# Attention's weights split once in the experts' stage and kept in DRAM; value rows split from PSUM

## The diff under test

In the experts' stage every round also loads one row block of attention's weights (128 x 1280: q, k and v, output, repacked by the host into one array), ScalarE copies its high part, VectorE subtracts the low part, and both are stored to DRAM, for 16 rounds. In attention the high and low parts are loaded straight into the tiles that TensorE reads, q and output weights into two halves, with no split. ScalarE copies keys and the values' high part out of PSUM (two copies of 128 columns for one of 256), VectorE subtracts the values' low part from PSUM, and a PSUM bank that held k and v is free again only after that. The last row tile's transpose of the next sequence is done at unit 10 of the third group and not at unit 0 of the fourth; the normalised rows have two buffers, not four, and are made at units 5, 7, 8, 9.

```diff
@@ -45,6 +45,7 @@
 REP = QH // KVH
 QK_EPS = 1e-6
 MASKED = -1e30
+ATT = 2 * REP * DH + 2 * DH
 
 LE, RANK = 8, 64
 KR = LE * RANK // P
...
@@ -999,6 +1000,10 @@
         h_hi = sb("h_hi", [P, MF * P], F32R)
         h_lo = sb("h_lo", [P, MF * P], F32R)
         yo = sb("yo", [P, 2, D])
+
+        a_raw = sb("a_raw", [P, ATT]) if also else None
+        a_hi = sb("a_hi", [P, ATT], F32R) if also else None
+        a_lo = sb("a_lo", [P, ATT], F32R) if also else None
         ps = ctx.enter_context(nc.psum_tensor(f"e{first}_ps", [P, 8, 512], F32))
         idx_ld = [sem(f"idx_ld{i}") for i in range(2)]
...
@@ -1069,14 +1075,27 @@
                     after(eng, lo_ready[j], e)
                     part(e)
 
+            def store_part(i):
+                eng.wait_ge(a_lo_ready, i + 1)
+                eng.dma_start(dr["w_hi"][i], a_hi[:, :].bitcast(F32)).then_inc(a_stored, 16)
+                eng.dma_start(dr["w_lo"][i], a_lo[:, :].bitcast(F32)).then_inc(a_stored, 16)
+
             with if_reached(eng):
 
                 eng.wait_ge(prep, 2)
                 load_expert(0, 0, 0)
                 load_expert(1, 1, 0)
+                if also:
+                    eng.dma_start(a_raw[:, :], io["w_att"][0]).then_inc(a_ld, 16)
                 with eng.Fori(1, ROUNDS) as i:
                     for q in range(2):
                         load_expert(i * 2 + q, q, i)
+                    if also:
+                        store_part(i - 1)
+                        eng.dma_start(a_raw[:, :], io["w_att"][i]).then_inc(a_ld, 16)
+                if also:
+                    store_part(ROUNDS - 1)
+                    eng.wait_ge(a_stored, 32 * ROUNDS)
 
         @block.gpsimd
         def _(eng):
@@ -1160,6 +1179,10 @@
                     if not (end and n // count == 1):
                         for j in split_at(n):
                             split(j, e + 1, (n // count + 1) % 2)
+                    if also and n == count - 1:
+                        eng.wait_ge(a_ld, i * 16 + 16)
+                        after(eng, a_stored, i * 32)
+                        eng.activation(a_hi[:, :], a_raw[:, :], ACT.Copy).then_inc(a_hi_ready, 1)
 
             with if_reached(eng):
                 for j in range(3):
@@ -1212,6 +1235,10 @@
                     if not (end and n // count == 1):
                         for j in split_at(n):
                             split(j, e + 1, (n // count + 1) % 2)
+                    if also and n == count - 1:
+                        eng.wait_ge(a_hi_ready, i + 1)
+                        eng.tensor_tensor(a_lo[:, :], a_raw[:, :], a_hi[:, :].bitcast(F32), ALU.subtract)\
+                           .then_inc(a_lo_ready, 1)
 
             with if_reached(eng):
 
@@ -1317,14 +1344,13 @@
                 5: [(TAKE_Q, 1)], 6: [(TURN_Q, 0)], 7: [(TAKE_Q, 2), (TURN_Q, 1)], 8: [(TURN_Q, 2)],
                 9: [(TAKE_Q, 3)], 10: [(TURN_Q, 3)]}
 
-        ROWS_AT = {(KVH - 2, 6): 0, (KVH - 2, 8): 1, (KVH - 2, 10): 2, (KVH - 1, 0): 3}
+        ROWS_AT = {(KVH - 2, 6): 0, (KVH - 2, 8): 1, (KVH - 2, 9): 2, (KVH - 2, 10): 3}
         AFTER_TURN = (0, 1, 2, 3, 6, 8)
         START = [(TURN_X, t) for t in range(TPS)] + [(TAKE_KV, t) for t in range(TPS)] +\
                 [j for s in range(2, NU) for j in PLAN.get(s, [])]
 
         def plan(g, s, end):
-            rows = [(TURN_X, ROWS_AT[g, s])] if (g, s) in ROWS_AT and not end else []
-            return (rows if g == KVH - 1 else []) + PLAN.get(s, []) + ([] if g == KVH - 1 else rows)
+            return PLAN.get(s, []) + ([(TURN_X, ROWS_AT[g, s])] if (g, s) in ROWS_AT and not end else [])
 
         ORDER = [[j for s in range(NU) for j in plan(g, s, False)] for g in range(KVH)]
         JOBS_B = sum(len(o) for o in ORDER)
@@ -1334,7 +1360,7 @@
 
             if g == 0 and isinstance(b, int) and b == 0:
                 return START.index((what, t))
-            during = KVH - 2 if what == TURN_X and t < TPS - 1 else (g - 1) % KVH
+            during = KVH - 2 if what == TURN_X else (g - 1) % KVH
             order = ORDER_END if isinstance(b, int) and b == SEQS - 1 and g > 0 else ORDER
             earlier = len(START) + sum(len(o) for o in ORDER[:during]) + order[during].index((what, t))
             return earlier + (b - 1 if g == 0 else b) * JOBS_B
@@ -1343,8 +1369,7 @@
 
             return 6 + job(b if isinstance(b, int) else 1, g, what, t) % 2
 
-        shapes = ([P, KD, 2 * DH], [P, KD, REP * DH], [P, REP, D])
-        raw = [sb(f"raw{j}", s) for j, s in enumerate(shapes)]
+        shapes = ([P, 1, KD, 2 * DH], [P, 2, KD, REP * DH], [P, 2, REP, D])
         w_hi = [sb(f"w_hi{j}", s, F32R) for j, s in enumerate(shapes)]
         w_lo = [sb(f"w_lo{j}", s, F32R) for j, s in enumerate(shapes)]
...
@@ -1353,21 +1378,20 @@
         st6 = sb("st6", [P, TPS, 6])
         mv = sb("mv", [P, TPS, 2])
         sd = sb("sd", [P, 2, TPS])
-        xn = sb("xn", [P, TPS, D])
+        xn = sb("xn", [P, 2, D])
         x_hi = sb("x_hi", [P, KD, SEQ], F32R)
         x_lo = sb("x_lo", [P, KD, SEQ], F32R)
         gsp = sb("gsp", [P, TILES, TOP_K], U32)
-        kv = sb("kv", [P, TPS, 2 * DH])
+        kr = sb("kr", [P, TPS, DH])
         sqk = sb("sqk", [P, TPS, DH])
-        v_hi = sb("v_hi", [P, 2, TPS, DH], F32R)
-        v_lo = sb("v_lo", [P, 2, TPS, DH], F32R)
+        v_hi = sb("v_hi", [P, KVH, TPS, DH], F32R)
...
@@ -1421,45 +1443,37 @@
 
         @block.sync
         def _(eng):
-            kvs = io["w_kv"].rearrange("(k p) n -> p k n", p=P)
-            qs = io["w_q"].rearrange("(k p) n -> p k n", p=P)
-            os = io["w_o"].rearrange("(h p) n -> p h n", p=P)
-
-            def load_in(n, g):
-                after(eng, lo_ready[KV], n)
-                eng.dma_start(raw[KV][:, :, :], kvs[:, :, g * 2 * DH:(g + 1) * 2 * DH]).then_inc(w_ld[KV], 16)
-                after(eng, lo_ready[Q], n)
-                eng.dma_start(raw[Q][:, :, :], qs[:, :, g * REP * DH:(g + 1) * REP * DH]).then_inc(w_ld[Q], 16)
-
-            def load_out(n, g):
-                after(eng, lo_ready[O], 2 * n)
-                eng.dma_start(raw[O][:, :, :], os[:, g * REP:(g + 1) * REP, :]).then_inc(w_ld[O], 16)
+
+            at = (slice(REP * DH, REP * DH + 2 * DH), slice(0, REP * DH), slice(REP * DH + 2 * DH, None))
+
+            def load(j, m, g, half):
+                for w, part in ((w_hi, "w_hi"), (w_lo, "w_lo")):
+                    eng.dma_start(w[j][:, half, :, :].bitcast(F32), dr[part][g * KD:(g + 1) * KD, :, at[j]].rearrange("k p n -> p k n"))\
+                       .then_inc(w_ld[j][half], 16)
 
             def sequence(b, begin, end):
                 for g in range(KVH):
                     n = b * KVH + g
-                    load_out(n, g)
                     if not (end and g >= KVH - 2):
-                        load_in(n + 2, (g + 2) % KVH)
+                        eng.wait_ge(job_ps, job(b, g, TAKE_Q, TPS - 1) + 1)
+                        load(Q, n + 2, (g + 2) % KVH, g % 2)
+                        eng.wait_ge(job_ps, job(*following(b, g), TAKE_KV, TPS - 1) + 1)
+                        load(KV, n + 2, (g + 2) % KVH, 0)
+                    if not (end and g == KVH - 1):
+                        after(eng, w_ps, n * TPS)
+                        load(O, n + 1, (g + 1) % KVH, (g + 1) % 2)
 
             eng.dma_start(qks[:, :], io["qk_scale"]).then_inc(c_ld, 16)
-            load_in(0, 0)
-            load_in(1, 1)
+            load(KV, 0, 0, 0)
+            load(Q, 0, 0, 0)
+            load(O, 0, 0, 0)
+            load(Q, 1, 1, 1)
+            eng.wait_ge(job_ps, job(0, 0, TAKE_KV, TPS - 1) + 1)
+            load(KV, 1, 1, 0)
             sequences(eng, sequence)
 
         @block.gpsimd
         def _(eng):
-            def low(j, m):
-                eng.wait_ge(hi_ready[j], m + 1)
-                eng.tensor_tensor(w_lo[j][:, :, :], raw[j][:, :, :], w_hi[j][:, :, :].bitcast(F32), ALU.subtract)\
-                   .then_inc(lo_ready[j], 1)
-
-            def low_output(n, part):
-                eng.wait_ge(hi_ready[O], 2 * n + part + 1)
-                at = slice(part * (REP // 2), (part + 1) * (REP // 2))
-                eng.tensor_tensor(w_lo[O][:, at, :], raw[O][:, at, :], w_hi[O][:, at, :].bitcast(F32), ALU.subtract)\
-                   .then_inc(lo_ready[O], 1)
-
             def add_row(b, t, k):
 
                 after(eng, y_added[t], (b * TOP_K + k) * 16)
@@ -1482,14 +1496,6 @@
                 eng.wait_ge(ssq_ready, n * TPS + t + 1)
                 chain.done(eng.tensor_tensor(ssq[:, 1, at], ssq[:, 0, at], eps[:, 1, :], ALU.add))
                 eng.tensor_tensor(rs[:, par, at], ssq[:, 1, at], half[:, 0:REP], ALU.pow).then_inc(rs_ready, 1)
-
-            def split_v(bg, gd, chain):
-                par = gd % 2
-                eng.wait_ge(job_read, job(*bg, TAKE_KV, TPS - 1) + 1)
-                chain.done(eng.tensor_tensor(v_hi[:, par, :, :], kv[:, :, DH:],
```

(133 more changed lines are left out.)

## What the kernel has to compute

```python
# routed experts: C = 2*(T*6//32) = 768 slots each
g = einsum('ecd,edf->ecf', xe, w_gate); u = einsum('ecd,edf->ecf', xe, w_up)   # F = 352
ye = einsum('ecf,efd->ecd', silu(g) * u, w_down)
y  = sum(y_tok.reshape(T, 6, D) * topk_w[..., None], axis=1) + shared(x)
# attention: x is layer-normed, 16 heads, 4 kv heads, causal
q = qknorm(x @ Wq.T, q_scale); k = qknorm(x @ Wk.T, k_scale); v = x @ Wv.T
o = softmax(causal(q @ k.T / sqrt(128))) @ v
x = x + o @ Wo.T
```

## Where the time went without the edit

| what | value |
| --- | --- |
| median of 3 runs | 3222.71 us |
| the profiled execution: its time, its span | 3222.83 us, 3221.0 us |
| busy over the span: PE, DVE, ACT, POOL | 2857.4, 1665.2, 1230.3, 938.0 us |
| stretch 2010 to 2090 us (into attention): PE, DVE, ACT, POOL busy; clock; DMA share | 14.81, 13.79, 10.65, 46.32 us; 0.57; 0.65 |
| stretch 2090 to 2980 us (attention): PE busy, five windows summed | 116.96 + 179.27 + 180.45 + 180.84 + 148.55 = 806.07 us of 890 |
| 2420 to 2620 us within it: PE, DVE, ACT, POOL busy; clock; DMA share | 180.45, 136.77, 110.34, 93.67 us; 0.97; 0.27 |

### Its profile

One profiled execution on the slowest core, in us unless ns is written; L12 is line 12 of the kernel. 1 busy time (PEld: TensorE's weight loads), 2 busy tenths in 40 slices (PEclk: granted clock), 3 DMA queues, 4 the chain that ended last, 5 costly groups with the idle time before them and its releaser, 6 DMA issues. The chain is left out here.

```text
span 3221.0 us, 40619 instructions
## 1 busy us (share of the span) xinstructions
PE 2857.4 (89%) x14418; PEld 2229.5 (69%) x14418; DVE 1665.2 (52%) x2877; ACT 1230.3 (38%) x2336; POOL 938.0 (29%) x782
## 2 busy tenths in 40 slices
PE   7989899896799889999999999288898998999798
PEld 3655546464577679999999998166676776777554
DVE  5565556654433244444444443157667667676532
ACT  3222233222211144444444443155555555555311
POOL 0423315141333321111111110565365265233000
PEclk8989899897799889999999999599999999999899
DMA  4000000001600065555544452644143153110001
GB/s 150 1 1 1 0 0 0 1 1 61 235 14 13 2 195 159 159 159 159 159 156 156 155 158 82 131 93 85 40 91 80 40 97 81 34 46 27 27 14 39
DMA packets 158497, 249.54 MB, mean 77 GB/s; under 512 B 31713, under 2 KB 73569, under 8 KB 158369
## 3 DMA queue, kind: packets, MB, share of 16 engines
q1 hardware_dynamic: 112800, 155.48, 15.4%
q0 software_dynamic: 27136, 58.84, 8.6%
q10 hardware_dynamic: 18432, 33.56, 2.7%
HBM read 188.56 MB, written 59.28 MB: 77 GB/s over the span
## 5 line engine op out<-in xcount | busy, mean ns | idle before, releaser
L1241 PE MATMUL e_ps<-e_w_hi,e_x_hi 128*128 128x352 f32 x1024 | 354.6, 346 | 0.0
L1243 PE MATMUL e_ps<-e_w_hi,e_x_lo 128*128 128x352 f32 x1024 | 332.6, 325 | 0.0
L1242 PE MATMUL e_ps<-e_w_lo,e_x_hi 128*128 128x352 f32 x1024 | 330.7, 323 | 0.0
L1612 ACT ACTIVATE t_pr<-t_ps,t_nb,t_rs 128x128 f32<-128x128 f32 (+3 forms) x256 | 157.0, 619 | 250.2 <-DVE t_nb L1727 249.8
L1857 PE MATMUL t_ps<-t_w_hi,t_x_hi 128*128 128x512 f32 (+1 forms) x512 | 185.7, 363 | 32.2 <-DVE t_x_lo L1702 13.7
L1119 ACT ACTIVATE e_x_hi<-e_ps 128x512 fp32r<-128x512 f32 x128 | 76.5, 598 | 340.1 <-PE e_ps L1234 340.1
L1242 PEld LDWEIGHTS e_ps<-e_w_lo,e_x_hi 128*128 128x128 f32 x1024 | 193.8, 189 | 0.0
L1241 PEld LDWEIGHTS e_ps<-e_w_hi,e_x_hi 128*128 128x128 f32 x1024 | 193.6, 189 | 0.0
L1243 PEld LDWEIGHTS e_ps<-e_w_hi,e_x_lo 128*128 128x128 f32 x1024 | 192.1, 188 | 0.0
L1738 DVE TENSOR_SCALAR t_pr<-t_pr,t_rinv 128x128 f32<-128x128 f32 (+3 forms) x256 | 182.2, 738 | 6.3
L1917 PE MATMUL t_ps<-t_kT,t_qT 128*128 128x512 f32 (+3 forms) x512 | 180.2, 451 | 0.9 <-issue 0.9
(11 more groups left out here) (302 smaller groups left out, 7075.0 us busy)
## 6 DMA issues: line engine op xcount, KB each, us to landing
expert_rows<-e_yo ACTq DMA_DIRECT2D x128, 256.0 KB, 3.6
e_raw_g<-in_w_gate SPq DMA_DIRECT2D x32, 704.0 KB, 4.4
e_raw_u<-in_w_up SPq DMA_DIRECT2D x32, 704.0 KB
expert_rows<-r_zrow SPq DMA_DIRECT2D x2, 8192.0 KB, 43.6
e_raw_d<-in_w_down SPq DMA_DIRECT2D x32, 512.0 KB, 4.2
t_raw<-in_w_q SPq DMA_DIRECT2D x16, 1024.0 KB, 5.1
t_raw<-in_w_o SPq DMA_DIRECT2D x16, 1024.0 KB, 5.5
t_raw<-in_w_kv SPq DMA_DIRECT2D x16, 512.0 KB, 3.4
```

The source lines that it names most:

```text
L1241: eng.matmul(out, hi, w_hi[w][:, q, k, :], start=(k == 0), stop=False)
L1242: eng.matmul(out, hi, w_lo[w][:, q, k, :], start=False, stop=False)
L1243: mm = eng.matmul(out, lo, w_hi[w][:, q, k, :], start=False, stop=(k == ks - 1))
L1612: ins = eng.activation(pr[:, (g * NU + u) % PRS, k * w:(k + 1) * w], ps[:, (g * NU + u) % 2, k * w:(k + 1) * w], ACT.Exp, bias=nb[:, c:c + 1],
```

## Expected

TensorE sets attention's pace but idles some 85 us there. About 58 us of waits and 8 us of clock go, 15 us of costs come: net about 51 us less, 3171 us, range 3140 to 3200.

## On the chip

New time over old: 0.976, so faster.

The changed kernel took 3143.78 us (median of 4 runs, 3143.35 to 3145.63) against 3221.73 us for the one before: a ratio of 0.976, 95% interval 0.9746 to 0.9775, some 78 us less. The time lies inside the forecast range (3140 to 3200), near its lower end, 27 us under the point of 3171. The profiled execution spans 3141.6 us.

What follows compares the result with a forecast made beforehand.

Steps and rivals of the forecast that it cites:

- The step on the removed waits: Attention: TensorE's waits shrink by about 58 us, nearly all of 21.7 for scaled keys, 14 of 19.7 for normalised weights.
- VectorE's value splits: Attention: four small splits per head group, a condition for bank reuse, add 0.5 us a group over 16 groups, 8 us.
- The row order: Attention: turning the last row tile two steps ahead of its projection removes 11 of 13.7 us waiting for rows' low part.
- The clock term: Attention: fewer holes in TensorE's work mean fewer stretches below full clock, 8 us more gained.
- The wait on q's copy: Attention: TensorE's 12.7 us wait for ScalarE's copy of q loses 7 us.
- The costs: Added time of 15 us: 8 for value splits, 4 for extra weights beside the row sums, 3 in the experts' stage.
- The doubled loads ahead of the row sums: Ahead of attention: 3 MB more of weights loaded beside the row sums cost 4 us.
- The way to end slower: Attention: doubled weight traffic makes TensorE wait for a DMA in every group, 4 us times 16, 3235 us; slower 0.03.

## Looking back

### Why the prediction was right, and where it was off

The forecast was faster, 3171 us in a range of 3140 to 3200; measured 3143.78, 78 us less instead of 51.

**The main cause.** GpSimd's large subtractions between SBUF tensors held up VectorE's scalings in SBUF, and TensorE waited for their results. In the kernel before, a scaling of 512 columns begun 0.2 us after a subtraction of 4.55 us took 4.63 us and ended 0.3 us after it, where one begun clear of any subtraction took 0.66. With those subtractions alone cut to a few columns the kernel took 3149.65 us against 3223.62, 74 us less. With GpSimd kept busy for about as long by powers of 128 x 4 elements in their place it took 3154.42 us, 69 us less, and a scaling begun within the powers took 0.48 us (the mean of all 64 of 512 columns was 1360 ns before, 490 with the cut, 508 with the powers): it is what the subtractions do to SBUF operations, not how long GpSimd is away. The Trainium skill, "SBUF — State Buffer", section "Who interferes with whom", says that a VectorE operation in a 2-port mode and a GpSimd one contend for a shared port pair, and that the first one issued holds it for its whole instruction. The 4.63 beside 4.55 us agrees with that rule; the scaling of 0.48 us, begun inside a power of 1.0 us, was not held, and there the measurement decides. The same section has operations with at most one SBUF input outside the 2-port modes free of this. The trace agrees: VectorE's subtraction for the transposed weights, with one input in PSUM, never took over 693 ns in the kernel before, and its form of 512 columns has a mean of 685 ns before and after.

**The step on the removed waits was right in kind and too small.** The prediction took 21.7 us (keys), 14 of 19.7 (normalised weights), 11 of 13.7 (low part of the rows), 7 of 12.7 (q's copy) and 5 of the rest, 58 us, and set 8 against it for VectorE's value splits: a net of 50. TensorE's idle time in the stage fell by 66.0 us, from 100.8 to 34.8. Nearly the whole of each of the first three went (in the whole stage, 23.4 to 0.8, 21.3 to 2.2 and 13.7 to 0.2), 8.1 of the fourth (13.4 to 5.3), and the value splits made TensorE wait 0.5 us, not 8. The largest of the other waits, for the low part of the transposed weights, did not shrink (12.6 to 13.6).

**The row order had its size, in part by other means.** Turning the last row tile earlier was priced at 11 us within the sum; alone it took 13.4 us off (3210.24 against 3223.62, interval 4.5 to 20.6), and together with the cut of the subtractions 88.6, near the sum of both. Alone it removed the three waits of 13.7 us, but those for normalised weights and keys grew by 8 (21.3 to 27.1 and 23.4 to 25.2): TensorE's idle time fell by 8 us and its busy time by 4.6. So 11 to 13 us came out right, while "the wait goes and the rest stays" did not.

**The clock term was less than half of what was measured.** 8 us were taken for fewer stretches below full clock. The same 4576 matmuls kept TensorE busy 873.17 us at a mean granted clock of 0.97 before and 854.44 at 0.99 after: 18.7 us. It is in the 74 us of the cut subtractions too (busy 855.40 there, 17.8 less, and idle 44.1, 56.7 less).

**The wait on q's copy had another cause.** The prediction took 7 us off ScalarE's copy of q, and named nothing for it but that ScalarE's splits of the weights go. With ScalarE's splits alone cut the wait stayed (13.6 us, 13.4 before); with GpSimd's subtractions alone cut it fell to 6.2. So ScalarE's splits were not what delayed it; that ScalarE came late because VectorE's held results came late to it is inferred (with the subtractions cut, ScalarE's idle time for VectorE's results fell from 249.8 to 207.2 us in the stage), not shown. After the subtractions and the row order were dealt with, cutting ScalarE's splits as well changed nothing beyond the noise: 3138.27 against 3136.11 us.

**The costs were 15 us on paper and mostly absent.** The experts' stage was priced at 3 us; it has the same length, 854.4 against 854.0 us, with 23.7 us more on VectorE and 20.4 on ScalarE. The doubled loads ahead of the row sums were priced at 4 us; the step from the experts' last transpose to attention's first grew from 78.7 to 80.9, 2.2 us. Attention with single loads and almost no weight split is as long as the changed one, 888.9 against 889.2 us, though there GpSimd still split the values. What no step named is the low-rank stage, 4.5 us longer (177.5 to 182.0 us, from the last output product's start to the end) with the same instructions and nearly the same waits: its granted clock was 0.79 in the first 40 us and 0.98 in the rest before, 0.74 and 0.95 after. With the row order and the cut subtractions it is 0.74 and 0.95 as well (181 us), with the subtractions alone cut 0.79 and 0.98 (177 us), with ScalarE's splits alone cut 0.70 and 0.96 (182 us), and others lie between. What sets it was not found.

**That the time fell inside the range owes something to luck.** The other mis-sized terms all made the gain too small: waits, value splits, clock and costs. Without the 4.5 us of the low-rank stage, which no step named, the kernel would have taken about 3139 us, just under the range.

**The way to end slower**, late reloads of the doubled weights in every group, did not occur: no wait for a weight load stands among TensorE's waits in attention, at 109 GB/s against 59.

By stage: -1.8 us up to the experts' first transpose, +0.4 in the experts, +2.2 to attention's first transpose, -84.7 in attention, +4.5 after it, together -79.4, the difference of the two spans (3221.0 and 3141.6).

### What to carry to other kernels

Look for VectorE operations whose longest time is many times their median, and see in the timeline which GpSimd operation ends with them; that loss stands in the waits under VectorE's name, and, as inferred here, under ScalarE's too where it is queued behind. Work that only has to be done once per launch is worth moving to a stage where TensorE is at 100% and ScalarE and VectorE at 44%: 44 us of it cost 0.4 us there. When waits are summed for a forecast, count the matmuls' own time as well: it shrank by more than a quarter of what the waits did.

### What the runs showed of the hardware that was not expected

- What GpSimd does, not how long it is busy, decides whether VectorE is held: 4.63 us for a scaling of 512 columns beside a subtraction of 2048 columns in SBUF, 0.48 beside 128 x 4 powers of 1.0 us each.
- Cutting ScalarE's copies alone took 26.8 us off while the 512-column scalings fell from a mean of 1360 to 878 ns with GpSimd's subtractions at full length; on top of the row order and the cut subtractions it was worth nothing. That the cost of the collision depends on when the two operations meet, so that a cut on a third engine can look like a gain of its own, is the likely reading, not a shown one.
- With GpSimd busy on powers, TensorE's idle time in attention was the same as with the plain cut (43.6 and 44.1 us), but its busy time was 863.84 against 855.40 us at a granted clock of 0.98 against 0.99. Why was not found.
